# The tail of a two-layer graph network: stages one after another, and the same work as pipelines

### What is the reference?

```python
h = _gat(x, src, dst, W3, a_src3, a_dst3, b3, 1, OUT, False)   # third attention layer, 256 out
r = jax.nn.relu(h @ M1 + mb1)                                  # 256 -> 256
r = jax.nn.relu(r @ M2 + mb2)                                  # 256 -> 128
return r @ M3 + mb3                                            # 128 -> 256
...
x = x + _L1_gnn_ref(xn, ...) + _L1_mix_ref(xn[None], ...)[0]
x = x + _L1_ffn_ref(_layernorm(x, axis=-1)[None], ...)[0]
...
# _L1_ffn_ref
all_out = _experts_mlp(x, eW1, eb1, eW2, eb2, eW3, eb3)        # 4 experts, 256 -> 128 -> 64 -> 256
shared = _shared_mlp(x, sW1, sb1, sW2, sb2, sW3, sb3)          # 256 -> 256 -> 128 -> 256
gates = jax.nn.softmax(x @ gW + gb, axis=-1)
topv, topi = jax.lax.top_k(gates, TOPK)
topw = jax.nn.softmax(topv, axis=-1)
...
return shared + gated
```

### What was edited?

Behind the third attention layer the stages become three. The attention leaves its rows in SBUF. `stage_dense` takes groups of four tiles through transpose, three dense layers, the add into X and the row statistics. `stage_norm_logits` has norm, transpose and router logits in one program. `stage_last_ffn` computes the gates while the first group's hidden layers run, puts each hidden layer of group j+1 beside an output product of group j, adds the last biases as one more product per tile, and stores each tile when it is done. Also: the X rows come back during the third project stage, the two stages ar1 and sv are folded into their neighbours, the first block's norm and logits use the new stage, and in all four project stages the score columns lie behind the columns of W, so that the small matmuls for the scores disappear. The core of the diff:

```diff
+def stage_gat_project(nc, m, g, feed, KC, w, att_s, att_d, bias, AL, HX, kept=None, ahead=None):
...
+    PARTS = max(HF // 256, 1)
+    HP, WP = H // PARTS, HF // PARTS
+    SC = 2 * H // PARTS
...
+        if kept is not None:
+            s.sems.append(kept)
...
-                    last = nc.tensor.matmul(scores(k), xs[:, k, c, :], wa[:, c, :], start=(c == 0), stop=(c == KC - 1))
+                for x in range(PARTS):
+                    for c in range(KC):
+                        last = nc.tensor.matmul(banks(k)[:, x, 0:WP + SC], xs[:, k, c, :], wt[:, c, x, :], start=(c == 0), stop=(c == KC - 1))
                 last.then_inc(full, 1)
 
...
-                                            psh[0:R, RING3[k], 0:HF].rearrange("p (h f) -> p h f", h=H),
-                                            bt[:].rearrange("p (h f) -> p h f", h=H), ALU.add).then_inc(h_free, 1)
-                    nc.vector.tensor_scalar(AL[:, 0:2 * H, ds(t, 1)], scores(k).unsqueeze(2), -1.0, None, ALU.mult).then_inc(al_free, 1)
+                    nc.vector.tensor_tensor(HX[:, ds(t, 1), :, 0:F].rearrange("p o (x h) f -> p (o x) h f", x=PARTS),
+                                            banks(k)[:, :, 0:WP].rearrange("p x (h f) -> p x h f", h=HP),
+                                            bt[:].rearrange("p (x h f) -> p x h f", x=PARTS, h=HP), ALU.add).then_inc(h_free, 1)
+                    nc.vector.tensor_scalar(AL[:, 0:2 * H, ds(t, 1)].rearrange("p (x n) o -> p x (n o)", x=PARTS), banks(k)[:, :, WP:WP + SC],
+                                            -1.0, None, ALU.mult).then_inc(al_free, 1)
 
         @block.scalar
         def _(act):
...
                 t = i * 2 + p
-                yt = y[:, gp, :]
+                yt = y[:, gp, :] if g.out != "plain" else cols(OUT[:, ds(t, 1), :])
                 pool.wait_ge(inverted, q * T + t + 1)
...
+def stage_dense(nc, m, a, ROWS, X, back, mean, rstd):
...
+            def turn(g):
+                if g > 0:
+                    pe.wait_ge(left_in, g)
+                    pe.wait_ge(right_in, g)
+                for c in range(2):
+                    for x, t in enumerate(FOURS[g]):
+                        last = nc.tensor.transpose(pst[:, c, x * R:(x + 1) * R], ROWS[:, t, c * P:(c + 1) * P], m.ident[0:R, 0:R])
+                last.then_inc(turned, 1)
+
+            def layer1(g):
+                pe.wait_ge(left_in, g + 1)
+                pe.wait_ge(right_in, g + 1)
+                for o in range(2):
+                    if g > 0:
+                        pe.wait_ge(first_out, 2 * g - 1 + o)
+                    for c in range(2):
+                        last = nc.tensor.matmul(psh[:, o, 0:wide(g)], w1[:, c, o * P:(o + 1) * P], xT[:, g % 2, c, 0:wide(g)], start=(c == 0), stop=(c == 1))
+                    last.then_inc(first, 1)
+
+            def layer2(g):
+                pe.wait_ge(first_out, 2 * g + 2)
+                if g > 0:
+                    pe.wait_ge(second_out, g)
+                for c in range(2):
+                    last = nc.tensor.matmul(psh[:, 2, 0:wide(g)], w2[:, c, :], r1[:, g % 2, c, 0:wide(g)], start=(c == 0), stop=(c == 1))
+                last.then_inc(second, 1)
+
+            def layer3(g):
+                pe.wait_ge(second_out, g + 1)
+                for x, t in enumerate(FOURS[g]):
+                    if t > 2:
+                        pe.wait_ge(added, t - 2)
+                    nc.tensor.matmul(psy[0:R, t % 3, 0:D], r2[:, g % 2, x * R:(x + 1) * R], w3[:], start=True, stop=True).then_inc(third, 1)
+            turn(0)
+            pe.wait_ge(loaded, 16 * 5)
+            for g in range(NGR + 1):
+                if g + 1 < NGR:
+                    turn(g + 1)
+                if g < NGR:
+                    layer1(g)
+                if g > 0:
+                    layer3(g - 1)
+                if g < NGR:
+                    layer2(g)
...
+            for g in range(NGR + 1):
+                if g + 1 < NGR:
+                    copy(g + 1)
+                if g > 0:
+                    for t in FOURS[g - 1]:
+                        dve.wait_ge(third, t + 1)
+                        nc.vector.tensor_tensor(X[:, t, :], X[:, t, :], psy[0:R, t % 3, 0:D], ALU.add).then_inc(added, 1)
+                        nc.vector.drain()
+                        sums.take(t, X[:, t, :])
+            sums.finish(dve)
...
+def stage_norm_logits(nc, m, name, rows, mean, rstd, outT, w, b, E, PR, kept=None):
...
+            def turn(t):
+                pe.wait_ge(normed, t + 1)
+                if t >= RINGS:
+                    pe.wait_ge(copied, t - RINGS + 1)
+                for c in range(2):
+                    last = nc.tensor.transpose(ps[:, t % RINGS, c * R:(c + 1) * R], row(t)[:, c * P:(c + 1) * P], m.ident[0:R, 0:R])
+                last.then_inc(turned, 1)
+
+            def logits(t):
+                pe.wait_ge(copied, t + 1)
+                for c in range(2):
+                    last = nc.tensor.matmul(psl[0:R, 0, t * E:(t + 1) * E], outT[:, c, t * R:(t + 1) * R], wt[:, c, :], start=(c == 0), stop=(c == 1))
+                return last
+            for t in range(3):
+                turn(t)
+            pe.wait_ge(loaded, 32)
+            for t in range(T):
+                if t + 3 < T:
+                    turn(t + 3)
+                last = logits(t)
+            last.then_inc(full, 1)
...
                 for t in range(T):
...
+                    nc.vector.tensor_tensor(X[:, t, :], X[:, t, :], rows[:, 0, :], ALU.add)
...
                     nc.vector.scalar_tensor_tensor(out=DOTS[:, x, :], in0=psd[:, 0, x * P:(x + 1) * P], scalar=1.0 / N, in1=m.pairmask, op0=ALU.mult, op1=ALU.mult)
...
+                    for k in range(U):
+                        t = i * U + k
+                        wait_apart(sp, s.tick, rp.free[0], t + 3)
+                        tile_dma(sp, KEEP[:, ds(t, 1)].rearrange("p o d -> p (o d)"), cols(X[:, ds(t, 1), :]), kept)
 
         @block.gpsimd
         def _(pool):
...
+def stage_last_ffn(nc, m, a, xT, PR, X, OUT):
...
         for e in range(E):
-            layers.append((P, [e1[:, e, c, :] for c in range(2)], xin, g1[:, e, :], c1[:, e:e + 1], 0))
...
+            for e in range(E):
...
+            for t in range(T):
+                sp.wait_ge(rows_done, t + 1)
+                tile_dma(sp, OUT[t * R:(t + 1) * R], X[:, t, :], stored)
+            sp.wait_ge(stored, 32 * T)
...
+            def layer(j, n):
+                rows, left, right, _, _ = layers[n // 2]
+                c0, c1 = half(n % 2)
+                job = j * JOBS_ + n
+                if job > 3:
+                    pe.wait_ge(h_ready, job - 3)
+                for c, lhs in enumerate(left):
+                    src, k = right[c]
+                    x = xT[:, k, j * GROUP + c0:j * GROUP + c1] if src == "x" else src[:, k, c0:c1]
+                    last = nc.tensor.matmul(psh[0:rows, job % 4, 0:c1 - c0], lhs, x, start=(c == 0), stop=(c == len(left) - 1))
+                last.then_inc(h_full, 1)
+
+            def product(j, n):
+                k, y = divmod(n, E + 1)
+                t, at = j * U + k, j * YS + n
+                if n == 0:
+                    pe.wait_ge(h_ready, (j + 1) * JOBS_)
+                if at > 2:
+                    pe.wait_ge(y_free, at - 2)
+                to = psy[0:R, at % 3, 0:D]
+                if y == 0:
+                    nc.tensor.matmul(to, h2[:, j % 2, k * R:(k + 1) * R], w3[:], start=True, stop=False)
+                    last = nc.tensor.matmul(to, gT[:, t * R:(t + 1) * R], b3[:], start=False, stop=True)
+                else:
+                    last = nc.tensor.matmul(to, g2[:, j % 2, y - 1, k * R:(k + 1) * R], e3[:, y - 1, :], start=True, stop=True)
+                last.then_inc(y_full, 1)
+
+            def turn(g):
+                if g > 0:
+                    pe.wait_ge(gate_moved, g)
+                for x, t in enumerate(FOURS[g]):
+                    last = nc.tensor.transpose(pst[0:E, 0, x * R:(x + 1) * R], GATE[:, :, t], m.ident[0:R, 0:R])
+                last.then_inc(gate_turned, 1)
+            pe.wait_ge(w_in, 16 * (E + 3))
+            for n in range(JOBS_):
+                if n == 2 * (2 + E):
+                    pe.wait_ge(late_in, 16 * 8)
+                if n == FIRST_TURN:
+                    pe.wait_ge(gates_ready, 1)
+                layer(0, n)
+                if FIRST_TURN <= n < FIRST_TURN + len(FOURS):
+                    turn(n - FIRST_TURN)
+            pe.wait_ge(gate_moved, len(FOURS))
+            LAG = 3
+            for j in range(GROUPS_):
+                for n in range(YS + LAG):
+                    if j + 1 < GROUPS_ and n < JOBS_:
+                        layer(j + 1, n)
+                    if n >= LAG:
+                        product(j, n - LAG)
...
+            gm.compute(dve)
+            nc.vector.drain().then_inc(gates_ready, 1)
+            for t in range(T):
+                for y in range(E + 1):
```

(153 more changed lines are left out.)

307 lines of the change are left out of this document (135 added, 172 removed).

### What does the profiler show before the change?

The page is one execution under the profiler, slowest core; times in us unless marked ns, Lnnn a source line. Parts: engine busy times, 40 slices in busy tenths (PEclk is TensorE's granted clock), DMA queues, the critical chain, the costliest instruction groups (busy, mean ns, idle before and its releaser), DMA issues. The chain is left out here.

```text
span 5570.1 us, 94226 instructions
## 1 busy us (share of the span) xinstructions
PE 4657.3 (84%) x34254; PEld 4166.0 (75%) x34254; DVE 3214.9 (58%) x2815; ACT 2853.6 (51%) x3886; POOL 1528.0 (27%) x1308
## 2 busy tenths in 40 slices
PE   1554779999998469938699999979999998897698
PEld 1453457999998369934399999948999997786454
DVE  4894213887887401134388888717888882552222
ACT  0662133777776024313078877716778773443222
POOL 3001000221222310040146666602666661010100
PEclk9776788999999589969899999989999999998767
DMA  2672011333332245520144434323443442553000
GB/s 47 110 141 39 3 69 45 91 95 87 101 92 57 84 154 182 185 81 16 47 105 102 107 98 105 82 62 94 106 103 98 108 101 58 141 129 79 7 11 23
DMA packets 212766, 479.79 MB, mean 86 GB/s; under 512 B 117787, under 2 KB 158886, under 8 KB 189417
## 3 DMA queue, kind: packets, MB, share of 16 engines
q1 hardware_dynamic: 178982, 436.39, 30.1%
q0 software_dynamic: 24720, 30.26, 2.6%
q10 hardware_dynamic: 8736, 8.39, 0.5%
HBM read 391.43 MB, written 83.35 MB: 85 GB/s over the span
## 5 line engine op out<-in xcount | busy, mean ns | idle before, releaser
L1105 PE MATMUL g2a_pso<-HX,g2a_wt 125*125 125x129 f32 x5000 | 602.7, 274 | 8.0 <-DVEq L952 4.7
L1105 PE MATMUL g1a_pso<-HX,g1a_wt 125*125 125x129 f32 x5000 | 603.1, 274 | 4.5 <-ACT g1a_wt L989 3.3
L1105 PE MATMUL g0a_pso<-HX,g0a_wt 125*125 125x65 f32 x5000 | 595.1, 274 | 4.8 <-ACT g0a_wt L989 3.3
L1105 PEld LDWEIGHTS g0a_pso<-HX,g0a_wt 125*125 125x125 f32 x5000 | 585.2, 193 | 5.3 <-ACT g0a_wt L989 3.4
L1105 PEld LDWEIGHTS g2a_pso<-HX,g2a_wt 125*125 125x125 f32 x5000 | 576.3, 189 | 8.4 <-DVEq L952 4.9
L1105 PEld LDWEIGHTS g1a_pso<-HX,g1a_wt 125*125 125x125 f32 x5000 | 576.8, 189 | 5.0 <-ACT g1a_wt L989 3.5
L989 ACT ACTIVATE g0a_wt<-g0a_pst 125x1000 f32<-125x1000 f32 (+1 forms) x300 | 312.0, 1040 | 199.6 <-PE g0a_pst L1092 199.6
L922 DVE SCALAR_TENSOR_TENSOR g0a_x<-g0a_als,g0a_cd,HX 125x3125 f32<-125x3125 f32 x100 | 347.4, 3474 | 110.9 <-PE g0a_pst L1092 101.7
L922 DVE SCALAR_TENSOR_TENSOR g2a_x<-g2a_als,g2a_cd,g2a_as 125x3125 f32<-125x3125 f32 x100 | 358.7, 3587 | 81.3 <-PE g2a_pst L1092 71.3
L922 DVE SCALAR_TENSOR_TENSOR g1a_x<-g1a_als,g1a_cd,g1a_as 125x3125 f32<-125x3125 f32 x100 | 358.1, 3581 | 81.4 <-PE g1a_pst L1092 71.5
L989 ACT ACTIVATE g2a_wt<-g2a_pst 125x1000 f32<-125x1000 f32 (+1 forms) x300 | 312.2, 1041 | 170.3 <-PE g2a_pst L1092 170.3
(11 more groups left out here) (428 smaller groups left out, 8429.4 us busy)
## 6 DMA issues: line engine op xcount, KB each, us to landing
g0a_nl<-lowered SPq DMA_DIRECT2D x50, 1367.2 KB
g1a_nl<-lowered SPq DMA_DIRECT2D x50, 1367.2 KB
g2a_nl<-lowered SPq DMA_DIRECT2D x50, 1367.2 KB
moe_wa<-in_L_ffn_W SPq DMA_DIRECT2D x56, 1024.0 KB, 4.9
lowered<-counts_nl SPq DMA_DIRECT2D x25, 1367.2 KB
g3a_nl<-lowered SPq DMA_DIRECT2D x25, 1367.2 KB
g0a_nl<-lowered SPq DMA_DIRECT2D x50, 158.7 KB
g1a_nl<-lowered SPq DMA_DIRECT2D x50, 158.7 KB
```

What stands on the lines that cost most here:

```text
L1105: last = nc.tensor.matmul(pso[0:R, unit(q, 0, k) % 2, 0:F + 1], wt[:, side, j * R:(j + 1) * R], HX[:, a, q * HG + k % HG, :], start=(a == ...
```

### What were the times without the change?

| what | us |
|---|---|
| median of 3 runs (5581.7 to 5585.99) | 5582.71 |
| the profiled execution's own time | 5571.72 |
| its span in the trace | 5570.1 |
| last instruction of VectorE in the third attention layer, at | 5103.70 |
| ld1, tn, m1, m2, m3: to the last add into X | 5104 to 5227.3 |
| st6, nm6: first and last instruction | 5228.0 to 5254 |
| gt1r, then gt1g: VectorE's first and last | 5254.6 to 5274.9, 5275.6 to 5286.3 |
| gt1b | 5287 to 5317 |
| ffn: first weight load issued, last add into X | 5317.8 to 5554 |
| st: to the end of the span | 5554 to 5570.1 |
| stages ar1 (add two rows to X) and sv (store X): first issue, first issue of the next stage | 2674.0 to 2706.1 |

### What happened to the run time?

Faster: a run takes 4.4% less time than it did.

The kernel went from 5582.2 us (median of 4 runs, 5568.1 to 5586.0) to 5338.05 us (median of 4 runs, 5325.2 to 5339.6): a ratio of 0.9562, 95% interval 0.954 to 0.9584, 244 us less. The profiled run has a span of 5336.7 us against 5570.1.

A forecast was written before the change was run, and what follows sets the result against it. The tail was taken as bound by stages in a row, each carried by TensorE starting cold. Savings of 67, 16, 42, 53, 22 and 50 us sum to 250, so 5330 us, range 5270 to 5400.

The forecast's parts named there:

- Dense: Attention's end to row statistics, 134 us: becomes TensorE's own work near full clock, 57 us, 67 with edges; 67 us saved.
- Norm with logits: Norm and logits share a stage, tiny logit matmuls stay: 36 us become 28, here and in first block; 16 saved.
- Gates and bias product: In the tail: gate math (11 us) hides behind hidden layers, bias product (31.2 us) goes into ffn; 42 us saved.
- ffn: Interleaved groups take 34 us, products at twice the clock; stage 199 us instead of 252; 53 saved.
- ar1 and sv: Before the tail: the two stages take 32 us and leave about 10 of adds in the mixer; 22 saved.
- Project stages: Eight records a tile become four of nearly the old width: 10 us for g0 and g1, 15 for g2 and g3; 50.
- The other side: Interleaved streams stay at half clock, dense 115 us, ffn groups 63, earlier stages win nothing: about 5600 us; slower given 0.02.

### Why was the prediction right, and where it was not?

**The main cause.** With the new tail alone, and everything ahead of it as before, the kernel took 5417.7 us against 5590.7: about 170 of the 244 us are the tail's, and by the traces it went from 466.4 to 304.2 us. It was a row of stages, each started after a barrier, in which TensorE was busy 352.6 of the 466.4 us, at a mean granted clock between 0.50 and 0.72; it is now three stages in which TensorE is busy 281.7 of 304.2 us, at 0.99 in the middle of dense and at 1.00 from ffn's second group on. So 91 of the 162 us are idle time of TensorE that went, and 71 are TensorE's work done in less time. The prediction said that TensorE carries each of the stages in the row; the row statistics (10.3 us) and the gate math (11.2 us) had none of its work, and they now run beside it. It forecast a gain of 250 us and 5330; measured were 244 and 5338.

- **Dense: 67 us forecast, 74.9 measured.** The sum, TensorE's work near full clock and some edges, was right in kind: 57 us of work and 67 for the stage were forecast, 50.8 and 59.7 measured. Two things make it up: with the groups one after another inside the new stage it took 97.4 us, so about 37 of the 75 us come from one stage in the place of six, without loads, fills and barriers, and about 38 from the overlap of two groups. Of the 38, 23 are waiting (TensorE idle for 31.6 us instead of 8.9, with 3.6 in a full group of four tiles); the other 15 are TensorE's work taking longer, most of it at the lower clock: layer 1 takes 5.3 us after a wait and 3.5 without. The Trainium skill, "TensorE: Matmul & The Clock Gate", under "What's actually happening", calls the low rate the default, from which activity releases TensorE; the trace agrees, with 0.99 in the pipelined stage and a mean of 0.87 over a group of the serial one.
- **Norm with logits: 16 us forecast for both places, 4.3 and 5.6 measured.** The step that failed is that two stages become one and 36 us become 28. TensorE's work of the two stages added up, 30.3 us before and 29.6 after; in the new stage it ran at 0.50 the whole time although its records fill 93% of the stage. Why it stays at 0.50 there no run shows. TensorE had been busy for 30.3 of the 37.0 us, so there was little else to save than the seam.
- **Gates and bias product: 42 forecast, 42.4 measured.** The gate math runs beside the first group's hidden layers. What the bias product costs in its new place is in ffn's time.
- **ffn: 53 forecast, 40.6 measured.** The mis-sized term is the group, 34 us forecast and 39.8 measured (159.1 us for four). The loads and the first group took 33.0 us, as forecast, and the last products with the last store 19.7 instead of 30. And the mechanism was wrong in one step: the products were to run at twice the clock because they stand between hidden layers. They do run at 1.00, but with the two streams one behind the other again they also run at 1.00, a group takes 35.2 us, and the stage 193.9 instead of 211.8. What raised the clock is VectorE's shorter step and a third output bank: in the kernel before, writing out the loop and adding the bank, without interleaving and with no other stage touched, took the kernel from 5573.3 to 5514.7 us and a product stretch from 24.3 to 13.9 us at 1.00. With a third bank alone the kernel took 0.9982 of the time before, with the written-out loop alone 0.9939. Before, VectorE needed 0.76 us a product where TensorE needs 0.48 at full rate; TensorE waited for VectorE in between, its clock fell to 0.50, and then the products came 0.85 us apart and more. That VectorE's step shrinks because its addresses and waits no longer come from loop registers is argued from the 0.27 us of idle time that went, for which, with the third bank alone, a line of the profile names nothing but VectorE's own issue (0.28 us); the runs changed the loops of three engines at once. The Trainium skill, "TensorE: Matmul & The Clock Gate", under "A second HAM failure mode: psum-queue depth-cycling", tells of a bf16 kernel that cycles through PSUM banks, whose TensorE idles a little between groups of matmuls and swings between the two rates; the trace with the third bank alone agrees, 1.00 and then 0.50 within one stretch.
- **What the interleaving costs.** Interleaved, a hidden-layer job takes 1.25 us (two chunks) or 0.67 (one chunk) and most products 0.62; in a row, 22 jobs take 19.3 us, which is 1.07 and 0.54 each, and a product of an expert 0.48. A group changes 38 times from one stream to the other and takes 4.4 us more than with the streams apart (39.6 us from its first product to the next group's, against 35.2): about 0.12 us a change. The prediction had taken both streams at their undisturbed length. Without the interleaving ffn's gain, by its stage times, would have been 58.5 us, above the 53 forecast.
- **ar1 and sv: 22 forecast, 22.4 measured. Project stages: 50 forecast, 52.3 measured** (46.0 to 37.8, 71.0 to 61.5, 141.4 to 125.7, 92.6 to 73.7 us by windows). The reason given, that eight TensorE records a tile become four of nearly the old width, holds for the first project stage, and the halving for the fourth. In the second, the one whose row was read, 200 records stay 200: per tile four of 512 columns and four of 8 become eight of 260. TensorE's busy time in the four stages fell by 56.2 us, from 288.4 to 232.2.
- **The other side**, streams that stay at half clock, did not come: four groups of ffn ran at 1.00. The 5600 us named for it do not follow from its terms: dense at 115 us, ffn groups at 63, and 8 and 42 us won at norm and gates give about 5575.

The near hit of the sum rests in part on luck, on errors that partly cancel: norm and ffn gave 18 us less than forecast, and dense, ar1 and the project stages 11 more.

### What carries over to other kernels?

A low granted clock in a stretch that looks full of TensorE records can be the effect of a consumer that is a little too slow: compare the consumer's step with TensorE's time at full rate, shorten the step (here by writing out the loop, with constants in place of loop registers) and give it one more buffer, before interleaving two streams. Interleaving pays where a stream has waits to fill, as in the dense stage, and costs a little at each change of stream where it has none: 17.9 us here in ffn. When stages are merged, add up the work of the engine that bounds them: if its clock does not rise, only the seams and the waits go away.

### What did the runs show of the hardware?

- A stretch that looks full need not have the full clock: in norm with logits TensorE's records fill 29.6 of 31.7 us, two thirds of the records being logit matmuls of four columns, and the granted clock is 0.50 from end to end.
- In the kernel before with ffn's loop written out and its two output banks kept, the same 25 products ran at a clock of 1.00 in two stretches and of 0.59 in a third of the same run (15.8, 15.9 and 22.7 us), and ten runs of that kernel spread over 56 us.
- Two float32 matmul streams that alternate on TensorE at 1.00, without a gap in its records, took 39.6 us a group; one behind the other, also at 1.00, they took 35.2.
- SyncE's issue of many small stores can outlast the stage: in the changed kernel the 50 stores of the X rows in the mixer's last stage are issued in pairs about 1.2 us apart, and the next stage's first load comes at 2678.4, 8.9 us after the last row was added.
